# Distance attention with its value and output weights combined, and the small cross-attention's values projected transposed and packed

**Profiler page.** One profiled execution on the slowest core, in us unless ns is written; L12 is line 12 of the kernel. 1 busy time (PEld: TensorE's weight loads), 2 busy tenths in 40 slices (PEclk: granted clock), 3 DMA queues, 4 the chain that ended last, 5 costly groups with the idle time before them and its releaser, 6 DMA issues. The chain is left out here.

```text
span 3164.5 us, 47645 instructions
## 1 busy us (share of the span) xinstructions
PE 2493.3 (79%) x16640; PEld 1852.4 (59%) x16640; DVE 1831.5 (58%) x7158; ACT 871.7 (28%) x1947; POOL 903.7 (29%) x1124
## 2 busy tenths in 40 slices
PE   5785889858996789958898688967899589976644
PEld 3574558645674557735686456745587356853432
DVE  2312448564658556485576656585485745674557
ACT  1112233222422224222332224222242223322211
POOL 0102224232153133341243222432332412433052
PEclk8698899978998889979999789979999789995767
DMA  6075236231452416332362305533253313623100
GB/s 239 31 263 189 101 93 224 99 135 47 154 187 102 156 46 192 127 134 101 107 233 99 126 34 170 185 112 132 80 196 112 138 67 110 231 66 112 27 0 7
DMA packets 215069, 392.32 MB, mean 124 GB/s; under 512 B 83728, under 2 KB 167952, under 8 KB 189616
## 3 DMA queue, kind: packets, MB, share of 16 engines
q1 hardware_dynamic: 208688, 372.49, 34.5%
q0 software_dynamic: 6144, 16.79, 1.5%
HBM read 350.55 MB, written 38.67 MB: 123 GB/s over the span
## 5 line engine op out<-in xcount | busy, mean ns | idle before, releaser
L984 PE MATMUL ps<-xbT,stream 128*128 128x128 f32 x2560 | 314.3, 276 | 12.3 <-DMA stream<-in_experts 11.7
L984 PEld LDWEIGHTS ps<-xbT,stream 128*128 128x128 f32 x2560 | 303.2, 192 | 26.2 <-DMA stream<-in_experts 17.6
L332 POOL TENSOR_TENSOR hTB<-pb,sbuf 128x2048 f32<-128x2048 f32 x32 | 152.5, 4776 | 381.7 <-DVE pb L2016 381.7
L561 POOL TENSOR_TENSOR rstdB<-veB,mhalf 128x2 f32<-128x2 f32 (+1 forms) x112 | 82.0, 732 | 608.2 <-DVE veB L1599 608.2
L561 POOL TENSOR_TENSOR rstdA<-veA,mhalf 128x3 f32<-128x3 f32 (+1 forms) x32 | 23.2, 725 | 614.0 <-DVE veA L1599 614.0
L1209 PE MATMUL ps<-ident,work 128*50 128x128 f32 x32 | 12.0, 376 | 192.2 <-POOL work L724 118.5
L997 PE MATMUL ps<-stream,hTA 128*128 128x256 f32 x640 | 152.5, 381 | 12.0 <-issue 7.6
L984 PE MATMUL ps<-xbT,ctxA 128*128 128x128 f32 x1280 | 157.5, 276 | 5.7 <-DMA ctxA<-in_experts 5.7
L984 PEld LDWEIGHTS ps<-xbT,ctxA 128*128 128x128 f32 x1280 | 151.5, 192 | 14.8 <-DMA ctxA<-in_experts 8.8
L1402 ACT COPY yb<-ps 128x256 f32<-128x256 f32 x120 | 44.3, 369 | 379.7 <-PE ps L997 379.7
L1233 PE MATMUL ps<-aTB,w1a 128*128 128x256 f32 x512 | 126.6, 391 | 19.3 <-ACT work L1524 17.6
(11 more groups left out here) (294 smaller groups left out, 5791.2 us busy)
## 6 DMA issues: line engine op xcount, KB each, us to landing
stream<-in_experts SPq DMA_DIRECT2D x88, 1024.0 KB, 5.2
stream<-in_experts SPq DMA_DIRECT2D x88, 512.0 KB, 6.0
ctxA<-in_experts SPq DMA_DIRECT2D x40, 1024.0 KB, 5.5
work<-in_ctxT SPq DMA_DIRECT2D x32, 1028.0 KB, 7.0
hTB<-in_ctxN SPq DMA_DIRECT2D x32, 1024.0 KB, 8.0
down<-in_experts SPq DMA_DIRECT2D x40, 512.0 KB, 6.4
ctxA<-in_ctxT SPq DMA_DIRECT2D x16, 1024.0 KB, 5.2
stream<-in_ctxT SPq DMA_DIRECT2D x16, 1024.0 KB, 8.0
```

Of the source, the lines that this page charges most:

```text
L332: return e.tensor_tensor(out.rearrange("p (a d h) -> p a d h", a=8, d=16), a.unsqueeze(2).broadcast_to([P, 8, 16, 16]), vals[:, t, :].rear ...
L561: nc.gpsimd.tensor_tensor(out[:, span(tag, p)], ve[:, span(tag, p)], mhalf[:, 0:len(PARTS[tag][p])], ALU.pow).then_inc(pool_done, O.step(t ...
L984: ins = mm(ps[:, 2 * (b % 2) + u, f * P:(f + 1) * P], wu[:, u, k, f * P:(f + 1) * P], xbT[:, b % 2, k, :], start=k == 0, stop=k == KT - 1)
```

**Timings so far.**

| | before |
|---|---|
| median of 3 runs | 3162.36 us (3154.28 to 3164.96) |
| the profiled execution: its time, its span | 3166.4 us, 3164.5 us |
| TensorE matmul busy | 2493.3 us (79%) |
| VectorE busy | 1831.5 us (58%) |
| ScalarE busy | 871.7 us (28%) |
| GpSimd busy | 903.7 us (29%) |
| mean granted TensorE clock | 0.883 of full speed |

**Computes.**

```python
def _L0_xattn_ref(q, k, v, Wq, bq, Wk, bk, Wv, bv, Wo, bo):
    ...
    K = (k @ Wk.T + bk).reshape(Bb, Tk, H, dh).transpose(0, 2, 1, 3)
    V = (v @ Wv.T + bv).reshape(Bb, Tk, H, dh).transpose(0, 2, 1, 3)
    idx = jnp.arange(H)[:, None] + s * jnp.arange(L)[None, :]
    Kg = jnp.take_along_axis(K, idx[None, :, :, None], axis=2)
    Vg = jnp.take_along_axis(V, idx[None, :, :, None], axis=2)
    attn = jax.nn.softmax(jnp.einsum('bhqd,bhld->bhql', Q, Kg) / math.sqrt(dh), axis=-1)
    out = jnp.einsum('bhql,bhld->bhqd', attn, Vg)
    return out.transpose(0, 2, 1, 3).reshape(Bb, Tq, Dd) @ Wo.T + bo

def _L0_attn_ref(x, wq, bq, wk, bk, wv, bv, wo, bo, w3d, b3d):
    ...
    V = (x @ wv.T + bv).reshape(B, S, H, hd).transpose(0, 2, 1, 3)
    pos = x @ w3d.T + b3d
    scores = -_pairwise_l2(pos)[:, None, :, :] * scale      # one matrix for all heads
    attn = jax.nn.softmax(jnp.where(causal[None, None], -jnp.inf, scores), axis=-1)
    out = jnp.einsum('bhqk,bhkd->bhqd', attn, V)
    return out.transpose(0, 2, 1, 3).reshape(B, S, D) @ wo.T + bo

x = x + _L0_xattn_ref(_layernorm(x), ctx, ctx, ...)
x = x + _L0_attn_ref(_layernorm(x), ...)
```

**Change tried.** In the distance attention the attention matrix is shared by all heads, so the product of the value weights and the output weights is formed once, in group 0 (`wvo`); the tiles are projected with it, and the output projection with its turn, copy and product is gone. The division by the softmax sum and the residual add become one VectorE instruction, and the loop is one slot shorter (`PERIOD` has one `f` less). In the small cross-attention the values are projected transposed, 32 head channels at a time into the four partition quarters, as the keys are; VectorE spreads them with the head mask (`valT`), TensorE transposes them (`vM`), and ScalarE copies them out (`valM`), which VectorE's masked copy did before. The scores move to another PSUM bank, and some VectorE steps are reordered.

```diff
@@ TensorE, small cross-attention, step i
-                                else:
-                                    pe.wait_ge(vec_done, V["valM", t - 1])
 ...
-                                            ins = mm(ps[S * j:S * (j + 1), f, 0:P], kt("wk0")[:, k, heads], keys,
+                                            ins = mm(ps[S * j:S * (j + 1), 0, f * P:(f + 1) * P], kt("wk0")[:, k, heads], keys,
                                                      start=k == 0, stop=k == KT - 1)
-                                    ins.then_inc(pe_done, PE.step("k0", t, f))
+                                for f in range(2):
+                                    for k in range(KT):
+                                        for j in range(P // S):
+                                            heads = slice(f * P + S * j, f * P + S * (j + 1))
+                                            ins = mm(ps[S * j:S * (j + 1), 0, 256 + f * P:256 + (f + 1) * P], kt("wv0")[:, k, heads],
+                                                     ctxA[t % 2][:, k, :, heads], start=k == 0, stop=k == KT - 1)
+                                ins.then_inc(pe_done, PE.step("v0", t))
 ...
-                                pe.wait_ge(vec_done, V["valM", t])
+                                pe.wait_ge(act_done, A["valM", t])
 ...
-                                for f in range(2):
-                                    pe.wait_ge(vec_done, V["keyT", t, f])
-                                    for b in range(BT):
-                                        for k in range(KT):
-                                            ins = mm(ps[:, f, b * P:(b + 1) * P], ctxA[t % 2][:, k, b, f * P:(f + 1) * P],
-                                                     kt("wv0")[:, k, f * P:(f + 1) * P], start=k == 0, stop=k == KT - 1)
-                                ins.then_inc(pe_done, PE.step("v0", t))
+                                pe.wait_ge(vec_done, V["keyT", t, 1])
                                 pe.wait_ge(act_done, A["qT", 1])
                                 if t >= 1:
-                                    pe.wait_ge(vec_done, V["sub0", t - 1])
+                                    pe.wait_ge(vec_done, V["l0", "o", t - 1])
 ...
                                 ins.then_inc(pe_done, PE.step("s0", t))
+                                pe.wait_ge(vec_done, V["valT", t])
+                                if t >= 1:
+                                    pe.wait_ge(act_done, A["valM", t - 1])
+                                for f in range(2):
+                                    for b in range(BT):
+                                        ins = tr(ps[:, 1 + f, b * P:(b + 1) * P], valT[:, f, b].rearrange("p j n -> p (j n)"), ident)
+                                ins.then_inc(pe_done, PE.step("vM", t))
@@ TensorE, group 0 only
+                            for m in range(KT):
+                                for k in range(KT):
+                                    ins = mm(ps[:, 7, m * D:(m + 1) * D], wvn[:, k, m * P:(m + 1) * P], kt("wo1")[:, k, :],
+                                             start=k == 0, stop=k == KT - 1)
+                            ins.then_inc(pe_done, PE.step("wvo"))
@@ TensorE, distance attention
-                                project(ps[:, 2 + t % 2, 0:D + 3], aTA, t, kt("wv1"), slice(0, D + 3)).then_inc(pe_done, PE.step("v1", t))
+                                project(ps[:, 2 + t % 2, 0:D + 3], aTA, t, wvo, slice(0, D + 3)).then_inc(pe_done, PE.step("v1", t))
 ...
-                        for i in range(T + 2):
+                        for i in range(T + 1):
 ...
-                            if i >= 2:
-                                t = i - 2
-                                pe.wait_ge(vec_done, V["l1", "o", t])
-                                if t >= 2:
-                                    pe.wait_ge(vec_done, V["x2", t - 2])
-                                out_proj("l1", t, 2 + t % 2, obA, oTA, "wo1")
@@ ScalarE, small cross-attention, step i
                             if i < T:
+                                act.wait_ge(pe_done, PE["vM", i])
+                                if i >= 2:
+                                    act.wait_ge(pe_done, PE["pv0", i - 2])
+                                nc.scalar.copy(valM[:, i % 2].rearrange("p f b n -> p f (b n)"), ps[:, 1:3, :]).then_inc(act_done, A.step("valM", i))
                                 act.wait_ge(vec_done, V["sub0", i])
@@ ScalarE, distance attention
-                            if i >= 2:
-                                o_turn("l1", i - 2, oTA, 2 + i % 2)
@@ VectorE, small cross-attention, step i (the sum and the reciprocal now stand ahead of keyT)
                             if i < T:
                                 t = i
-                                v.wait_ge(pe_done, PE["v0", t])
-                                if t >= 2:
-                                    v.wait_ge(pe_done, PE["pv0", t - 2])
-                                vv.tensor_tensor(valM[:, t % 2].rearrange("p f b n -> p (f b) n"),
-                                                 ps[:, 0:2, :].rearrange("p f (b n) -> p (f b) n", b=BT),
-                                                 hm.broadcast_to([P, 2 * BT, P]), ALU.mult).then_inc(vec_done, V.step("valM", t))
+                                if t >= 1:
+                                    v.wait_ge(pe_done, PE["vM", t - 1])
+                                for f in range(2):
+                                    mine = ps[:, 0, 256 + f * P:256 + (f + 1) * P].rearrange("p (b n) -> p b n", b=BT).unsqueeze(2)
+                                    vv.tensor_tensor(valT[:, f], mine.broadcast_to([P, BT, 4, 32]), hm.broadcast_to([P, BT, 4, 32]),
+                                                     ALU.mult).then_inc(vec_done, V.step("valT", t))
@@ VectorE, distance attention
-                                vv.tensor_scalar(obA[:, t % 2, :], ps[:, t % 2, 0:D], riA[:, 0:1], None,
-                                                 ALU.mult).then_inc(vec_done, V.step("l1", "o", t))
-                            if i == T + 1:
-                                scaled_part("n2", 0, xA, xnA)
-                            if i >= 2:
-                                t = i - 2
-                                v.wait_ge(pe_done, PE["l1", "wo", t])
                                 v.wait_ge(pool_done, O["xbn1", t])
-                                vv.tensor_tensor(xA[:, t, :], ps[:, 2 + t % 2, 0:D], xA[:, t, :], ALU.add).then_inc(vec_done, V.step("x2", t))
+                                vv.scalar_tensor_tensor(xA[:, t, :], ps[:, t % 2, 0:D], riA[:, 0:1], xA[:, t, :], ALU.mult,
+                                                        ALU.add).then_inc(vec_done, V.step("x2", t))
+                                if i == T:
+                                    scaled_part("n2", 0, xA, xnA)
```

More of the change, by code:

```diff
@@ L98, in load_layout @@
     return [("wq0", KT * D), ("wk0", KT * D), ("wv0", KT * D), ("wo0", KT * D), ("bq0", KT), ("bk0", KT),
-            ("bv0", KT), ("wv1", KT * (D + 3)), ("wo1", KT * D), ("bv1", KT),
+            ("bv0", KT), ("w3d", KT * 3), ("wo1", KT * D), ("bv1", KT),
             ("b3d", 3), ("router", KT * NE), ("w1x", KT * FF), ("b1x", FF // P), ("w2x", FF // P * D),
@@ L111 @@
 PERIOD = (
-    "bbbfbbfbfbbfbbfbfbfbfbfbfbfbffbfbfbbfbbffbfbffbfbbfbbfbffbfbbbfbbbffbfbbbffbbffbbbffbbbffffbbbbf"
-    "bfbffbbbffbfbbsffsfsbfsssbbssbsbfsssbbsfsfsbbsbbbsbssfsfsbbbbbfbffffbbbfbbbbbbbbbbbbbbbbfbbb"
+    "bbbfbbfbfbbfbbfbfbfbfbfbfbfbffbfbfbbfbbffbfbffbbbfbbfbffbfbbbfbbbffbfbbbffbbffbbbffbbbffffbbbbfb"
+    "fbffbbbffbfbbsffsfsbfsssbbssbsbfsssbbsfsfsbbsbbbsbssfsfsbbbbbfbffffbbbfbbbbbbbbbbbbbbbbfbbb"
 )
@@ L140, in build @@
         w = {n: sb(n, c) for n, c in load_layout()}
+        wvo = sb("wvo", KT * (D + 3)).rearrange("p (k n) -> p k n", k=KT)
         ps = ctx.enter_context(nc.psum_tensor("ps", [P, 8, 512], F32))
@@ L198, in build @@
         ctxA = [a.rearrange("p (k b n) -> p k b n", k=KT, b=BT) for a in (ctxA0, stream[:, 0, 0:2048])]
+        valT = stream[:, 1, 2048:3072].rearrange("p (f b j n) -> p f b j n", f=2, b=BT, j=4)
         keyT = stream[:, 1, 0:2048].rearrange("p (s f n) -> p s f n", s=2, f=2)
@@ L234, in build @@
         keysp = work[:, 0:NPH * NKEY].rearrange("p (a k) -> p a k", a=NPH)
+        wvn = work[:, NPH * NKEY:NPH * NKEY + KT * D].rearrange("p (k n) -> p k n", k=KT)
         rep64 = hTB[:, 2048:3072].rearrange("p (a k) -> p a k", a=NPH)
@@ L254, in build @@
         x_in = [sems["x_in%d" % t] for t in range(T)]
-        n_late = 16 * (len(load_layout()) - len(EARLY) + 2)
+        n_late = 16 * (len(load_layout()) - len(EARLY) + 3)
         ctxA_in, ctxB_in, ctxN_in, xb_in, yb_out = ([sems[n + "0"], sems[n + "1"]] for n in ("ctxA", "ctxB", "ctxN", "xb", "yb"))
@@ L345, in build @@
         TURNED.update(dict.fromkeys(("h2", "n5"), ((6, 0), (6, 256), (7, 0), (7, 256))))
-        TURNED.update(dict.fromkeys(("n1", "n2"), ((0, 0), (1, 0)) * 2))
```

(67 more changed lines are left out.)

2 lines of the change are left out of this document (1 added, 1 removed).

**Predicted.** The prediction took TensorE, in program order, to bound both changed stages. It summed 61 + 19 - 3 = 77 us, took off 10 for waits elsewhere, and expected 3095 us, between 3055 and 3130.

**Outcome.**

| | before | after |
|---|---|---|
| median | 3161.49 us (4 runs, 3154.28 to 3164.96) | 3069.89 us (4 runs, 3069.27 to 3075.09) |
| profiled execution, span | 3164.5 us | 3067.2 us |
| TensorE matmul busy | 2493.3 us (79%) | 2375.9 us (77%) |
| VectorE busy | 1831.5 us (58%) | 1821.0 us (59%) |
| ScalarE busy | 871.7 us (28%) | 890.3 us (29%) |

What follows compares the result with a forecast made beforehand.

Steps and rivals of the forecast that it cites:

- What bounds: TensorE, in program order: Both changed stages: TensorE works through two interleaved chains in program order, so any wait ahead of its next matmul is lost.
- Distance attention, 1.9 us x 32 = 61 us: Distance attention: turn, wait for ScalarE's copy and output product, 1.98 us a tile, all go; about 61 us saved.
- the wait of 0.46 us: Distance attention: TensorE's wait for ScalarE's copy before the output product, 0.46 us of the 1.98 us per tile.
- Cross-attention, 1.6 us a tile on paper: Small cross-attention: value projection of 3.84 us becomes 1.08 us plus transposes of about 1.2 us, saving 1.6 us a tile.
- New stalls of 0.6 and 0.8 us: Small cross-attention: scores wait for the previous tile's normalised output, 0.6 us; transposes for two masking products, 0.8 us.
- half a microsecond comes back: Small cross-attention: the 2.08 us wait in front of the output projection shrinks by about half a microsecond.
- net 19 us: Small cross-attention: saving after new stalls and the shorter output projection wait, 0.6 us x 32 tiles = 19 us.
- the strongest way to lose: Without the dense projection TensorE's clock falls more often: 3 us longer per tile, 96 us, about 3180 us; slower had 0.06.
- 3 us for combining the weights: Multiplying the value and output weights of the distance attention once costs about 3 us.
- 10 us for waits elsewhere: Anywhere outside the counted places: 10 us taken off the gain for waits that emerge elsewhere.

**Why the prediction was right, and which of its terms were not.**

The main cause of the 91.6 us is work and waiting that TensorE no longer has in its fixed order of instructions, in two stages. In the distance attention it lost an output product with a standstill per tile (54.2 us in the profiled pair), and in the cross-attention most of a dense projection per tile (36.3 us there, net of new waits, of which part is the clock of the two profiled executions). With the distance attention's part alone the kernel took 3108.75 us, with the cross-attention's part alone 3124.35 us, with both 3069.89 us, against about 3155 to 3161 us: within the noise the parts add, each in its own stage.

- **What bounds: TensorE, in program order, so that a wait ahead of its next product is lost.** Right in the main. With VectorE's 1.28 us mask in front of the transposes run twice, TensorE's wait there grew from 14.7 to 57.0 us and the kernel by 72 us: no other work stepped in. That a wait taken away always comes back as time is not shown: with one slot of the other group moved ahead of the end of the distance attention, its stages lost 5.0 us and the kernel took 3072.05 us.
- **Distance attention, 1.9 us x 32 = 61 us.** Right in kind, 7 us too much before the deduction for new waits. The removed stretch is 1.82 us from its first product to the start of the next one of the other group (1138.24 to 1140.06), so 7.3 us a group, and 1.2 us of it came back as a wait for the normalised tiles at the end of the loop. That leaves 6.1 us in each of seven groups (5.8 at an equal clock of 1.00, 44.4 to 38.6 us), and the first gave 11.8. Put back as unconnected work, the same products cost 1.09 us a tile and the stages regained 24.1 us; with ScalarE's copy between them they regained 44.5 us, and the time went to 3114.98 us. So the wait of 0.46 us, with the 0.27 us that the interrupted products take longer, is worth nearly as much as the work itself; the forecast had both in its 1.9 us. The last 9.7 us lie nearly all in the first group. With the work put back that way, the first group's products ran at a granted clock of 0.80 where the kernel before had 0.64, and VectorE's chain was shorter; how much each of the two gave, no run shows.
- **Cross-attention, 1.6 us a tile on paper.** Right: 3.84 us became 1.06 and 1.09 us, and over the span the replaced products fell from 128.1 to 77.1 us, which is 51.0 us or 1.6 us a tile. The page "TensorEngine Tiling (Array Packing)" of the Trainium skill, section Theoretical Speedup, allows up to a factor of 4 where one dimension is 32 or less. The trace agrees, with 3.6 for the projection.
- **New stalls of 0.6 and 0.8 us return nearly all, half a microsecond comes back, net 19 us.** The stalls were right in sum: 44.2 us, or 1.38 us a tile for the forecast 1.4. They were split otherwise. Ahead of the scores TensorE waits 0.92 us on average: 0.72 us in three tiles and 1.5 us in the first, which has no earlier tile's products to cover it. Ahead of the transposes it waits 0.46 us and not 0.8, since VectorE's mask took 1.28 us for two, not 1.4, and had begun 0.23 us before the scores did. The wait ahead of the output projection fell by 0.62 us, near the forecast, but in two steps of a group only, so that it gave back 10.4 us over all tiles (40.7 to 30.3) and not 16. (By its own figures the forecast's net is 0.7 us a tile, 22 us, and not 0.6.) These three terms make 51.0 - 44.2 + 10.4 = 17 us, close to the 19, and yet the stages gave 36.3 us, and 31.9 us with this part alone. The net was too small for what it left out. The other group's turns, served sooner by VectorE, waited 18.9 us before and 12.1 after. And the remaining products of the stage, the same instructions, took 296.8 us before and 277.1 after (without the combining of the weights), 19.7 us less.
- **The stage's remaining products, at nothing in the sum.** The 19.7 us are in good part luck of this pair. In five other profiled executions, one with the old projection and four with the packed one, the same remaining products took 287 to 289 us. Between those executions the stages differ by 27 to 30 us, 526.4 us with the old projection and 496.4 to 499.8 with the packed one. So the part is worth about 30 us in its stages, as an estimate from these. Why that is over 10 us more than the three terms make is shown only in part, by the 6.8 us of the other group's turns.
- **The clock.** The sum had no clock change in it, and the strongest way to lose was a fall, priced at 96 us. No fall came: in groups two to eight the stage was granted 0.83 to 0.95 before and 0.83 to 0.94 after. At equal clock a group gained 4.4 us (66.8 to 62.4 at 0.83) or 3.9 us (61.7 to 57.8 near 0.95); seven groups of these and 0.9 us of the first make about 30 us as well. The feared mechanism itself is real: with the mask run twice, slower products cost TensorE 21.6 to 35.2 us besides the longer wait. The page "TensorE: Matmul & The Clock Gate" of the Trainium skill, section A second HAM failure mode: psum-queue depth-cycling, tells of a kernel with 16-bit operands in which frequent short idle times of TensorE between groups of products make its clock swing between the two levels. The trace with the mask run twice agrees, with 0.85 at most in this stage.
- **3 us for combining the weights.** Near: its products took 3.7 us in the first group, inside its cross-attention stage, which even so took 72.2 us after and 73.1 before.
- **10 us for waits elsewhere.** Right in size: they came at the end of the distance attention, where the wait for the normalised tiles grew from 1.8 to 11.1 us, and they are already in the 54.2 us.

So the forecast gain of 67 us came out as 92 by the medians, 86 against the larger samples of the kernel before, and 97 in the profiled pair. Of the pair's 30 us more, the distance attention with its new wait gave 3 (54.2 for 61 less 10), the cross-attention with the combining of the weights 20 (36.3 for 19 less 3), and 7 lie outside the two stages. The span outside them took 2287.4 us before, 2284.0 with the distance attention's part alone, 2278.4 with the cross-attention's part alone and 2280.6 with both; no run isolates why.

**What to carry to other kernels.**

Price a product that waits for a copy from the start of its first turn to the start of what follows it: here 1.82 us, of which the bare work was 1.09. When a long product is cut that had covered another engine, list which wait each later instruction ends on, tile by tile, the first tile apart, since it has nothing from the tile before to hide behind. And compare a stage before and after at equal granted clock and in more than one execution, as the same code took 57.8 us at 0.94 and 62.4 us at 0.83, and a pair of executions showed 36.3 us where others showed 27 to 30.

**What the runs showed of the hardware that was not expected.**

A wait can cost more than its length. With VectorE's mask run twice, 42.3 us of additional waiting in front of the transposes cost 72 us of the kernel's time by the medians. In its stage they cost 71.4 us against the changed kernel's profile, because the granted clock there fell to 0.83 to 0.85 (0.67 in the first group, 0.79 in the changed kernel) and the same products took 393.1 instead of 357.9 us; against the slowest other execution of the stage they still cost 63.6 us. The granted clock of the same stage also differs from group to group, 0.83 to 0.94, with the same instructions in the same order; in the kernels that share the packed projection and mask once, a group at 0.83 took 62.4 to 62.9 us every time.
